# Context keys turned by DMA, pieces in a new order, and the remainder's P times V products stacked into two

## The chip, the cores and the metric

The kernel runs on one core of one Trainium2 chip. The metric is the device time of one execution in microseconds (us).

## The reference

Four residual steps on x (4 batches of 256 rows and 256 columns), each on the layer norm of x. The first is a cross-attention and nearly all of the time goes there:

```python
q = rms_norm((x @ wq).reshape(B, L, 16, 128), q_norm_w)
k = rms_norm((x @ wk).reshape(B, L, 4, 128), k_norm_w)
v = (x @ wv).reshape(B, L, 4, 128)
k_ctx = rms_norm((ctx @ wk_ctx).reshape(B, T, 4, 128), k_norm_w)   # T = 1601
v_ctx = (ctx @ wv_ctx).reshape(B, T, 4, 128)
q = q * cos + rotate_half(q) * sin
k = k * cos + rotate_half(k) * sin
k_full, v_full = concat([k_ctx, k]), concat([v_ctx, v])            # each kv head serves 4 heads
probs = softmax(q @ k_full.T / sqrt(128) + mask)                   # causal on the own keys only
out = (probs @ v_full) @ wo
```

After it come a feed-forward step with ternary weights, a linear attention with its gate, and a mixture of eight experts of which each row takes two.

## The kernel before

After a set-up of some 103 us and a preparation of the first keys, a loop runs over 16 groups (4 batches by 4 kv heads), and a tail does the other three steps. A group is 8 units: 4 query heads by 2 tiles of 128 rows. A unit has 1729 or 1857 columns of scores, of context keys (12 tiles of 128 and a remainder of 65) and own keys (one or two tiles).

Every product is made three times in f16 (`three`): each f32 number is split into a high and a low f16 part, and high by high, low by high and high by low are added up in PSUM. In a unit PE makes the scores (L1337 to L1339, four banks of up to 512 columns), DVE takes the maximum (L1898), ACT the exponential in two halves (`pr`, L1683, and `pr_end`), ACT and POOL make the high parts `ph` (L1587, L2151), DVE and POOL the low parts `pl` (L1918, L2154), SP turns both by DMA into `pT_h` and `pT_l` (`turn`, L1248 and L1251), and PE multiplies with the values (`pv`, L1505, L1506, L1509). The scores of a unit are written to the same four banks as those of the unit before, so they wait until ACT's exponentials have read these.

Between these run the jobs for the next group, at slots that the table `JOBS_AT` gives by hand, one list per unit; job lists of an engine are done after its work of the unit. A piece projects two tiles of rows for one kv head: `q0` and `q1` (queries), `self` (own keys and values), `rem` (the remainder of the context) and `ctx` 0 to 5. PE makes it, ACT (`piece_out`) takes sums of squares, copies the key rows to `kr` or the query rows to `qr`, and writes the values' high part to `v_h`; DVE writes the low part `v_l` (L1880). POOL, by its own table `POOL_AT`, makes the scale (`rs`, L2123 and L2124) and multiplies the rows by it (L2130), and adds the rotary part (`rope`, L2138 to L2143). All pieces of a group have a row of their own in `kr`.

Keys are turned by PE, in f32 (`transpose_kq`, L1456): steps 1 to 3 four context tiles each, step 4 the remainder, step 5 the own keys. ACT reads the turned keys from PSUM, multiplies by the norm weight, which is then one number per partition (`wcol`), and writes `kT_h` (L1670); DVE writes `kT_l` (L1892). Queries have a copy to `qn_h` (ACT), a low part `qn_l` (DVE, L1885) and two DMA transposes of four tiles (`turn_queries`, L1257), which SP issues in its queue after `turn` of units 3 and 6.

What else stands in SP's queue in the loop is the loading of other weights. Waiting instructions block what is behind them on the same engine.

## Time and profile before

| | us |
|---|---|
| median of 3 runs | 1249.26 |
| lowest, highest | 1245.73, 1253.2 |
| the profiled execution | 1247.73 |
| its span | 1245.9 |
| busy in the span: PE, DVE, POOL, ACT | 1151.2, 1015.7, 839.9, 816.6 |

Each group from the second to the fifteenth takes about 56.8 us of the span; the sixteenth has no keys to make for a next one. The first exponential of the loop stands at 134.12 us, and the tail begins after 1051 us. A row of a view gives the start and the length of an instruction; matmuls overlap in such rows, so the distance between starts is what one costs.

### The profile page before, as it was taken

What the parts mean: (1) busy time and instruction counts of PE and PEld (TensorE: products, weight loads), DVE (VectorE), ACT (ScalarE), POOL (GpSimd) and SP (SyncE); (2) the same over time, 40 slices, a digit from 0 to 9 for tenths busy, and PEclk for the clock granted to TensorE, in tenths of its full rate; (3) what the DMA queues carried; (4) which work ended last, traced back from release to release, by engine and by line L of the source; (5) the groups of instructions that cost most, each with busy time, mean ns of one, the idle gap of its engine ahead of it and who ended that gap; (6) DMA issues with size and microseconds to landing.
All of it is one profiled execution on the core that took longest, in us unless ns stands there. A gap on an engine that the chain in (4) does not pass through costs nothing.

```text
span 1245.9 us, 30134 instructions
## 1 busy us (share of the span) xinstructions
PE 1151.2 (92%) x11339; PEld 884.8 (71%) x11339; DVE 1015.7 (82%) x1950; ACT 816.6 (66%) x1897; POOL 839.9 (67%) x1004
## 2 busy tenths in 40 slices
PE   4988799999999999999999999999999986668898
PEld 3876477877778787777777777778778665336556
DVE  6676788988898888988888989889888887996752
ACT  4665577777767777777777777777777644347441
POOL 4984587786969596876869696877869532761132
PEclk9989899999999999999999999999999999889899
DMA  9990568877987869698779878677787998241053
GB/s 270 282 208 26 119 149 170 155 157 169 188 171 160 164 140 170 153 198 177 148 164 156 170 142 177 140 162 153 156 171 150 185 186 247 43 73 22 1 85 85
DMA packets 603889, 188.19 MB, mean 151 GB/s; under 512 B 581312, under 2 KB 596816, under 8 KB 603488
## 3 DMA queue, kind: packets, MB, share of 16 engines
q1 hardware_dynamic: 602720, 182.85, 70.9%
q0 software_dynamic: 1024, 3.42, 1.0%
q8 instruction: 90, 1.47, 0.5%
q14 instruction: 55, 0.45, 0.1%
HBM read 32.72 MB, written 8.26 MB: 33 GB/s over the span
## 4 chain that ended last, share of the span: by engine, by line
POOL 38%; PE 32%; DVE 15%; issue 5%; DMA 4%; ACT 3%; SPq 2%; POOLq 0%; DVEq 0%; ACTq 0%
PE PS L1337 6%; PE PS L1339 6%; PE PS L1338 6%; POOL rs L2124 5%; POOL rot L2138 5%; POOL ph L2151 4%; DVE mx L1898 4%; POOL kr L2130 4%; POOL rs L2123 3%; POOL pl L2154 3%; POOL qr L2143 3%; PE PS L1509 3%; POOL rot L2142 3%; PE PS L1505 2%; PE PS L1506 2%
## 5 line engine op out<-in xcount | busy, mean ns | idle before, releaser
L1898 DVE TENSOR_REDUCE mx<-PS 128x1 f32<-128x512 f32 (+2 forms) x512 | 294.2, 619 | 103.8 <-PE PS L1339 103.4
L1505 PE MATMUL PS<-v_h,pT_h 128*128 128x129 f16 (+1 forms) x1856 | 224.8, 221 | 0.9 <-ACT o_s L1587 0.8
L1506 PE MATMUL PS<-v_l,pT_h 128*128 128x128 f16 (+1 forms) x1856 | 224.7, 220 | 0.0
L2151 POOL CAST ph<-pr_end 128x705 f16<-128x705 f32 (+1 forms) x128 | 113.4, 886 | 144.5 <-ACT pr_end L1683 144.5
L1918 DVE TENSOR_TENSOR pl<-pr,ph 128x1024 f16<-128x1024 f32 x128 | 192.1, 1501 | 0.0
L1337 PE MATMUL PS<-kT_h,qT_h 128*128 128x512 f16 (+2 forms) x512 | 181.6, 355 | 7.6 <-ACT pr L1683 6.3
L1505 PEld LDWEIGHTS PS<-v_h,pT_h 128*128 128x128 f16 (+1 forms) x1856 | 182.3, 98 | 4.2 <-DMA pT_h<-ph 0.9
L1506 PEld LDWEIGHTS PS<-v_l,pT_h 128*128 128x128 f16 (+1 forms) x1856 | 182.4, 98 | 2.5
L1339 PE MATMUL PS<-kT_h,qT_l 128*128 128x512 f16 (+2 forms) x512 | 180.8, 353 | 0.0
L1338 PE MATMUL PS<-kT_l,qT_h 128*128 128x512 f16 (+2 forms) x512 | 180.8, 353 | 0.0
L1683 ACT ACTIVATE pr<-PS,nb 128x1024 f32<-128x1024 f32 x128 | 143.8, 1123 | 54.7 <-DVE nb L1906 54.7
L1653 ACT ACTIVATE sq<-PS 128x128 bf16<-128x128 f32 (+1 forms) x368 | 99.5, 287 | 81.7 <-PE PS L1339 81.3
L1509 PE MATMUL PS<-v_h,pT_l 128*128 128x129 f16 (+1 forms) x1856 | 130.4, 221 | 11.4 <-DMA pT_l<-pl 11.2
L1587 ACT ACTIVATE ph<-pr 128x1024 f16<-128x1024 f32 x128 | 136.4, 1065 | 0.0
L1509 PEld LDWEIGHTS PS<-v_h,pT_l 128*128 128x128 f16 (+1 forms) x1856 | 113.6, 98 | 13.5 <-DMA pT_l<-pl 13.5
L1587 ACT ACTIVATE o_s<-PS,rden 128x128 f32<-128x128 f32 x128 | 48.6, 380 | 111.3 <-DVE rden L1939 111.2
L1683 ACT ACTIVATE pr_end<-PS,nb 128x705 f32<-128x705 f32 (+1 forms) x128 | 117.1, 915 | 0.3 <-DVE pl L1918 0.3
L2154 POOL TENSOR_TENSOR pl<-pr_end,ph 128x193 f16<-128x193 f32 (+1 forms) x128 | 102.0, 797 | 19.8 <-POOL ph L2151 1.0
L1337 PE MATMUL PS<-wc_h,ctx 128*128 128x256 f16 (+1 forms) x416 | 113.8, 274 | 0.5 <-DVE v_l L1880 0.5
L1338 PE MATMUL PS<-wc_l,ctx 128*128 128x256 f16 (+1 forms) x416 | 113.7, 273 | 0.0
L1339 PE MATMUL PS<-wc_h,ctx 128*128 128x256 f16 (+1 forms) x416 | 113.6, 273 | 0.0
L2124 POOL TENSOR_TENSOR rs<-rs,mhalf 128x4 f32<-128x4 f32 (+1 forms) x97 | 101.7, 1048 | 7.6
(291 smaller groups left out, 2907.5 us busy)
## 6 DMA issues: line engine op xcount, KB each, us to landing
stage<-in_ctxT SPq DMA_DIRECT2D x8, 800.5 KB, 8.2
weights_kept<-relay SPq DMA_DIRECT2D x30, 128.0 KB, 2.3
ctx_kept<-ctx SPq DMA_DIRECT2D x4, 800.5 KB, 10.7
ctx<-ctx_kept SPq DMA_DIRECT2D x8, 400.2 KB, 4.2
relay<-in_w_lanes SPq DMA_DIRECT2D x14, 204.9 KB, 3.6
stage<-in_wq SPq DMA_DIRECT2D x4, 512.0 KB, 4.8
relay<-in_wo SPq DMA_DIRECT2D x4, 512.0 KB, 4.2
pT_h<-ph SPq DMA_TRANSPOSE x128, 3.8
```

The costliest lines, as they stand in the source:

```text
L1337: mm(o, ah, bh, start=start, stop=False)
L1338: mm(o, ah, bl, start=False, stop=False)
L1339: return mm(o, al, bh, start=False, stop=stop)
L1505: mm(PS[:, OB, 0:DH + 1], pT_h[0:rows, slot, t, :], v_h[0:rows, par, v, :], start=t == 0, stop=False)
L1506: mm(PS[:, OB, 0:DH], pT_h[0:rows, slot, t, :], v_l[0:rows, par, v, :], start=False, stop=False)
L1509: last = mm(PS[:, OB, 0:DH + 1], pT_l[0:rows, slot, t, :], v_h[0:rows, par, v, :], start=False, stop=t == len(tiles) - 1)
L1587: copy = lambda o, i, scale=1.0: act.activation(o, i, ACT.Copy, scale=scale)
L1683: act.activation(o, i, ACT.Exp, bias=nb[:, slot:slot + 1], scale=SCALE).then_inc(exp_done, 1)
L1898: dve.reduce_max(mx[:, c:c + 1], PS[:, c, 0:cols(u % LT, c)], AX_X).then_inc(mx_part, 1)
L1918: dve.tensor_tensor(pl[:, slot, at], src, ph[:, slot, at], ALU.subtract).then_inc(p_lo_made, 1)
L2124: last = pool.tensor_tensor(rs[:, 0:n], rs[:, 0:n], mhalf[:, 0:n], ALU.pow)
L2151: pool.tensor_copy(ph[:, slot, HALF:LAST + w], pr_end[:, 0:BANK + w]).then_inc(pool_hi, 1)
```

## The change

Context keys are no longer turned on PE. POOL multiplies the key rows by the norm weight (`wrow`, all partitions the same row) and by the scale; ACT copies four tiles to `kn_h`, DVE writes `kn_l`, and SP issues two DMA transposes of four tiles into `kT_h` and `kT_l` (new jobs `("k", 1)` to `("k", 3)`), after `turn` of units 3, 4 and 5; the queries' pairs go behind units 1 and 6. `kn_h` and `kn_l` exist once, so ACT's copy of a key step waits for the landing of the step before (`turned_k`). The rows in `kr` become a ring of 8 slots for the 12 context tiles, so a piece waits until the low part that still reads its slots is made (`rows_free`). The remainder and the own keys are still turned by PE, now in slot 5.

The pieces have a new order (`q0`, `q1`, `ctx` 0 to 5, `self`, `rem`), the tables of jobs and of POOL are written anew, and pieces 0 and 1 are made one group further ahead. The preparation follows the same new order.

In `pv` the remainder has 65 rows out of 128. Rows 65 to 127 of its tile in `v_h` now hold the first 63 rows of its low part, and its tile in `v_l` the high rows and the last 2 low rows. P's high part has its first 63 remainder columns repeated behind it, its low part the last 2. So two products stand for three. Three small DMAs per group move the value rows; POOL makes the repeated columns with two small casts per unit. The rope has three operations in place of four, and the scale is written over the sums (`ss`), without `rs`.

```diff
-PIECES = ["q0", "q1", "self", "rem"] + [("ctx", i) for i in range((CT - 1) // 2)]
+PIECES = ["q0", "q1"] + [("ctx", i) for i in range((CT - 1) // 2)] + ["self", "rem"]
-           [("piece", 5), ("q", 0), ("piece", 6)],
+           [("piece", 5), ("k", 1), ("piece", 6)],
...
+            if isinstance(kind, str):
+                return 0
+            return (halves_done(("k", 3), g - 1), halves_done(("k", 2), g - 1), halves_done(("k", 1), g))[kind[1] // 2]
...
                 wait(sp, pv_done, n - 1)
                 sp.dma_start_transpose(pT_h[:, slot, 0:w, :], ph[:, slot, 0:w * P]).then_inc(turned_hi[slot], 16)
...
+            def stack_low(g):
+
+                par = g % 2
+                sp.wait_ge(vs_lo, v_done(PIECES.index("rem"), g))
+                sp.dma_start(v_h[CREM:P, par, REM, 0:DH], v_l[0:SPARE, par, REM, 0:DH]).then_inc(rem_moved, 16)
+                sp.dma_start(v_l[CREM:STACK, par, REM, 0:DH], v_l[SPARE:CREM, par, REM, 0:DH]).then_inc(rem_moved, 16)
+
+            def stack_high(g):
+                par = g % 2
+                sp.wait_ge(rem_moved, 48 * g + 32)
+                sp.dma_start(v_l[0:CREM, par, REM, :], v_h[0:CREM, par, REM, :]).then_inc(rem_moved, 16)
...
+            def turn_keys(s, g):
+                par = g % 2
+                sp.wait_ge(q_lo, halves_done(("k", s), g))
+                for t, rows in ((kT_h, kn_h), (kT_l, kn_l)):
+                    sp.dma_start_transpose(t[:, par, (s - 1) * BANK:s * BANK].rearrange("p (t n) -> p t n", n=P), rows[:, :])\
+                      .then_inc(turned_k, 16)
...
-                if q:
-                    wait(act, q_lo, g * LT + int(kind[1]) - LT + 1)
+                wait(act, q_lo, rows_free(p, g))
...
+            def k_hi_part(s, g, par, bank=None):
+                act.wait_ge(pc_norm, pieces_done(PIECES.index(("ctx", 2 * s - 1)), g))
+                wait(act, turned_k, 32 * (3 * g + s - 1))
+                copy(kn_h[:, :], key_rows(s)).then_inc(q_hi, 1)
...
+            def k_lo_part(s, g, par, bank=None):
+                dve.wait_ge(q_hi, halves_done(("k", s), g))
+                dve.tensor_tensor(kn_l[:, :], key_rows(s), kn_h[:, :], ALU.subtract).then_inc(q_lo, 1)
...
+                if PIECES[ps[0]][0] == "ctx":
+                    pool.tensor_tensor(v, v, wrow[:, :].unsqueeze(1).broadcast_to([P, n, DH]), ALU.mult).then_inc(pool_step, 1)
...
                 pool.tensor_copy(ph[:, slot, HALF:LAST + w], pr_end[:, 0:BANK + w]).then_inc(pool_hi, 1)
+                pool.tensor_copy(ph[:, slot, LAST + w:LAST + w + SPARE], pr_end[:, rem:rem + SPARE]).then_inc(pool_hi, 1)
                 wait(pool, turned_lo[slot], 16 * (n // 2))
-                pool.wait_ge(pool_hi, n + 1)
+                pool.wait_ge(pool_hi, 2 * n + 2)
+                pool.tensor_copy(pl[:, slot, LAST + w:LAST + w + STACK - CREM], pr_end[:, rem + SPARE:BANK + w])\
+                    .then_inc(pool_lo, 1)
```

ACT in slot 2 of the first group of the loop, before: piece 5 (squares, key rows, value rows), the queries' copy, piece 6, a weight copy, the exponential of unit 4.

```order
L1653 ACTIVATE sq,ss<-PS 128x128 [waits pc_mm,pc_copy,pc_norm]
L1653 ACTIVATE sq,ss<-PS 128x128
L1587 ACTIVATE kr<-PS 128x256
L1587 ACTIVATE v_h<-PS 128x2x128
L1587 ACTIVATE qn_h<-qr 128x512 [waits turned_q1,rope_done]
L1653 ACTIVATE sq,ss<-PS 128x128 [waits pc_mm,pc_copy,pc_norm]
L1653 ACTIVATE sq,ss<-PS 128x128
L1587 ACTIVATE kr<-PS 128x256
L1587 ACTIVATE v_h<-PS 128x2x128
L1587 ACTIVATE wo_h<-relay 128x1024 [waits pw_in]
L1683 ACTIVATE pr<-PS,nb 128x1024 [waits p_lo_made,nb_done]
```

After:

```order
L1731 ACTIVATE sq,ss<-PS 128x128 [waits q_lo,pc_mm,pc_copy,pc_norm]
L1731 ACTIVATE sq,ss<-PS 128x128
L1666 ACTIVATE kr<-PS 128x256
L1666 ACTIVATE v_h<-PS 128x2x128
L1666 ACTIVATE kn_h<-kr 128x512 [waits turned_k,pc_norm]
L1731 ACTIVATE sq,ss<-PS 128x128 [waits q_lo,pc_mm,pc_copy,pc_norm]
L1731 ACTIVATE sq,ss<-PS 128x128
L1666 ACTIVATE kr<-PS 128x256
L1666 ACTIVATE v_h<-PS 128x2x128
L1666 ACTIVATE wo_h<-relay 128x1024 [waits pw_in]
L1766 ACTIVATE pr<-PS,nb 128x1024 [waits p_lo_made,nb_done]
```

The copy in the middle now reads context keys and waits for the turn of an earlier step; both pieces wait for low parts that DVE makes (`q_lo`), which the key pieces did not before.

PE around slot 5 of the third group, before: the end of P times V, the transposes of key step 1, and the scores of the next unit.

```order
L1506 MATMUL PS<-v_l,pT_h 128x128
L1505 MATMUL PS<-v_h,pT_h 128x129
L1506 MATMUL PS<-v_l,pT_h 128x128
L1509 MATMUL PS<-v_h,pT_l 128x129 x14
L1456 MATMUL PS<-ident,kr 128x128 x4
L1337 MATMUL PS<-kT_h,qT_h 128x512
L1338 MATMUL PS<-kT_l,qT_h 128x512
```

After: the end of P times V at the same unit.

```order
L1580 MATMUL PS<-v_h,pT_h 128x129
L1581 MATMUL PS<-v_l,pT_h 128x128
L1583 MATMUL PS<-v_h,pT_h 128x129
L1586 MATMUL PS<-v_h,pT_l 128x129 x13
L1588 MATMUL PS<-v_l,pT_l 128x129
L1413 MATMUL PS<-wsf_h,xT_h 128x512
L1414 MATMUL PS<-wsf_l,xT_h 128x512
```

The four transposes are gone from there, and piece 0's product (`wsf`, `xT`) is ahead of the next scores; eight more transposes, which stood behind those scores, are gone as well; the products of `pT_l` are one fewer with `v_h`, the last one reads `v_l`, and the remainder has one product with `pT_h`.

SP in a group, from `turn` of unit 4 on, before:

```order
L1248 DMA_TRANSPOSE pT_h<-ph 128x14x128 [waits pv_done,pool_hi,p_hi_made]
L1251 DMA_TRANSPOSE pT_l<-pl 128x14x128 [waits pool_lo,p_lo_made]
L1248 DMA_TRANSPOSE pT_h<-ph 128x15x128 [waits pv_done,pool_hi,p_hi_made]
L1251 DMA_TRANSPOSE pT_l<-pl 128x15x128 [waits pool_lo,p_lo_made]
L1248 DMA_TRANSPOSE pT_h<-ph 128x14x128 [waits pv_done,pool_hi,p_hi_made]
L1251 DMA_TRANSPOSE pT_l<-pl 128x14x128 [waits pool_lo,p_lo_made]
L1257 DMA_TRANSPOSE qT_h<-qn_h 128x4x128 [waits q_lo]
L1257 DMA_TRANSPOSE qT_l<-qn_l 128x4x128
L1248 DMA_TRANSPOSE pT_h<-ph 128x15x128 [waits pv_done,pool_hi,p_hi_made]
L1251 DMA_TRANSPOSE pT_l<-pl 128x15x128 [waits pool_lo,p_lo_made]
```

SP in a group after, from `turn` of unit 3 to `turn` of unit 5:

```order
L1295 DMA_TRANSPOSE pT_h<-ph 128x15x128 [waits pv_done,pool_hi,p_hi_made]
L1298 DMA_TRANSPOSE pT_l<-pl 128x15x128 [waits pool_lo,p_lo_made]
L1322 DMA_TRANSPOSE kT_h<-kn_h 128x4x128 [waits q_lo]
L1322 DMA_TRANSPOSE kT_l<-kn_l 128x4x128
L1344 DMA relay<-in_e_gate 128x512 [waits lane_sum]
L1295 DMA_TRANSPOSE pT_h<-ph 128x14x128 [waits pv_done,pool_hi,p_hi_made]
L1298 DMA_TRANSPOSE pT_l<-pl 128x14x128 [waits pool_lo,p_lo_made]
L1322 DMA_TRANSPOSE kT_h<-kn_h 128x4x128 [waits q_lo]
L1322 DMA_TRANSPOSE kT_l<-kn_l 128x4x128
L1295 DMA_TRANSPOSE pT_h<-ph 128x15x128 [waits pv_done,pool_hi,p_hi_made]
L1298 DMA_TRANSPOSE pT_l<-pl 128x15x128 [waits pool_lo,p_lo_made]
```

Two key transposes now stand behind each of three turns of P, where a pair of queries stood behind two of them in each group.

## Rows read from the trace of the kernel before

**Rows 1.** The page: the chain that ended last, share of the span by engine.

```profile
POOL 38%; PE 32%; DVE 15%; issue 5%; DMA 4%; ACT 3%; SPq 2%; POOLq 0%; DVEq 0%; ACTq 0%
```

**Rows 2.** Windows, one group: us; busy us (x instructions) of engines; PEclk; DMA share; GB/s.

```profile
578.54:635.38 56.84, 56.47 (x601) 44.40 (x602) 49.30 (x94) 41.55 (x108) 44.20 (x55) 1.00 0.77 158
```

**Rows 3.** Timeline of PE: start us, us, engine, line, operation, tiles, count [idle <-releaser].

```profile
578.54 0.63 PE L1456 MATMUL PS<-ident,kr 128*128 128x128 f32 x4 [0.22 <-POOL kr L2130]
579.00 0.22 PE L1505 MATMUL PS<-v_h,pT_h 128*128 128x129 f16 x1
...
580.65 0.22 PE L1506 MATMUL PS<-v_l,pT_h 65*128 65x128 f16 x1
580.70 1.04 PE L1509 MATMUL PS<-v_h,pT_l 128*128 128x129 f16 x15
```

**Rows 4.** PE's waits from 200 to 1100 us: total us, times, longest us.

```profile
PE PS L1509 <- DMA pT_l<-pl: 8.0, 7, 2.6
```

**Rows 5.** Timeline of ACT, the same group, columns as before.

```profile
615.64 0.28 ACT L1653 ACTIVATE sq<-PS 128x128 bf16<-128x128 f32 x1 [1.64 <-PE PS L1339]
...
616.68 1.13 ACT L1683 ACTIVATE pr<-PS,nb 128x1024 f32<-128x1024 f32 x1
...
620.22 1.05 ACT L1587 ACTIVATE ph<-pr 128x1024 f16<-128x1024 f32 x1
```

**Rows 6.** Timeline of DVE, the same group.

```profile
616.29 1.41 DVE L1918 TENSOR_TENSOR pl<-pr,ph 128x1024 f16<-128x1024 f32 x1
617.63 0.68 DVE L1885 TENSOR_TENSOR qn_l<-qr,qn_h 128x512 f16<-128x512 f32 x1
```

**Rows 7.** Timeline of PE, the first scores behind unit 4's exponential.

```profile
619.08 0.38 PE L1337 MATMUL PS<-kT_h,qT_h 128*128 128x512 f16 x1
```

**Rows 8.** Timeline of SP, the DMA issues of the same stretch.

```profile
617.74 1.51 SPq L1251 DMA_TRANSPOSE pT_l<-pl  x1
...
620.63 1.26 SPq L1257 DMA_TRANSPOSE qT_l<-qn_l  x1
```

**Rows 9.** The tile qT_l: from issue of its 32 transposes to landing.

```profile
DMA to landing us min/median/max: 2.5/2.5/5.3
```

**Rows 10.** Timeline of POOL, the group before and this one.

```profile
563.12 0.77 POOL L2151 CAST ph<-pr_end 128x705 f16<-128x705 f32 x1
...
564.54 0.72 POOL L2138 TENSOR_TENSOR rot<-kr,tab 128x256 f32<-128x256 f32 x1
565.35 0.46 POOL L2139 TENSOR_TENSOR rot<-kr,tab 128x128 f32<-128x128 f32 x1
...
592.66 0.20 POOL L2123 TENSOR_TENSOR rs<-ss,eps_rms 128x4 f32<-128x4 f32 x1 [2.60 <-ACT qr L1587]
...
601.08 1.52 POOL L2138 TENSOR_TENSOR rot<-qr,tab 128x256 f32<-128x256 f32 x1
...
616.59 1.17 POOL L2123 TENSOR_TENSOR rs<-ss,eps_rms 128x3 f32<-128x3 f32 x1
617.84 1.20 POOL L2124 TENSOR_TENSOR rs<-rs,mhalf 128x3 f32<-128x3 f32 x1
619.18 0.83 POOL L2130 TENSOR_TENSOR kr<-kr,rs 128x384 f32<-128x384 f32 x1
...
623.13 1.06 POOL L2143 TENSOR_TENSOR kr<-rot 128x256 f32<-128x256 f32 x1
...
634.20 1.04 POOL L2130 TENSOR_TENSOR kr<-kr,rs 128x512 f32<-128x512 f32 x1
```

**Rows 11.** The chain that ended last, before the loop: start us, us, what.

```profile
117.14 0.42 DVE kr L2041
...
131.46 2.26 DVE mx L1898 x4
```

**Rows 12.** The chain that ended last, in the same group.

```profile
595.83 1.29 POOL ph L2151
...
634.20 1.04 POOL kr L2130
```

More of the change, by code:

```diff
@@ L277, in build @@
         qn_l = sm("qn_l", [P, BANK], F16)
-        kT_h = sm("kT_h", [P, 2, KEY_COLS], F16)
-        kT_l = sm("kT_l", [P, 2, KEY_COLS], F16)
+        kn_h = sm("kn_h", [P, BANK], F16)
+        kn_l = sm("kn_l", [P, BANK], F16)
+        kT_h = sm("kT_h", [P, 2, KEY_ROOM], F16)
+        kT_l = sm("kT_l", [P, 2, KEY_ROOM], F16)
         qT_h = sm("qT_h", [P, 2, UNITS, P], F16)
@@ L560, in target @@
                 return g - 1
-            return g + 2 if job == ("piece", 0) else g + 1
+            return g + 2 if job in NEXT else g + 1
         def runs(job, g):
@@ L609, in kq_done @@
         def kq_done(steps, g):
-            return g * KQ_STEPS + max(KQ_AT[s] for s in steps) + 1
+            return g * len(KQ) + max(KQ.index(s) for s in steps) + 1
         def v_done(p, g):
@@ L1307, in _ @@
             wo_load(1)
-            for lt in range(LT):
-                turn_queries(lt, 0)
+            turn_queries(0, 0)
+            for t in (1, 2, 3):
+                turn_keys(t, 0)
+            stack_low(0)
+            turn_queries(1, 0)
+            stack_high(0)
             wo_load(2)
@@ L2058, in _ @@
                     wo_lo_part(1)
-                to = 1 if n == len(PREP_JOBS) - 1 else 0
+                to = prep_group(n)
                 kinds[kind](i, to, to, prep_bank(n))
-                while kind == "piece" and todo and (isinstance(todo[0], str) or todo[0] < i):
-                    e = todo.pop(0)
+                for e in PREP_NORM.get((kind, i), []) if to == 0 else []:
                     rope(e) if isinstance(e, str) else norm(e)
-                if kind == "piece" and i == NP - 1:
-                    for e in todo:
-                        rope(e) if isinstance(e, str) else norm(e)
             for c in range(CHUNKS):
@@ L2193, in _ @@
             pool.wait_ge(made_const, 2)
-            for ps in PREP_SCALES:
-                pieces(ps, 0, True)
+            for ps in SCALES:
+                scales(ps, 0).then_inc(rs_made, 1)
+            pieces((0,), 1)
+            rope("q00", 1)
             split_last(0, 0)
-            pieces((0,), 1)
+            rope("q01", 1)
+            pieces((1,), 1)
             row_scales, tail = tail_pool(pool, step)
```

236 lines of the change are left out of this document (136 added, 100 removed).

## Prediction

> **What bounds the kernel now.** I read the shares of the chain that ended last first, then the busy time in one group of the loop, then the PE rows and the chain inside that group. The chain puts 38% on POOL and 32% on PE [rows 1]; taken alone this says that POOL is the bound. The window of a group says otherwise: in 56.84 us PE is busy 56.47, DVE 49.30, POOL 44.20, ACT 41.55 [rows 2]. PE's rows confirm it, since the ends of matmuls are modelled but their starts are not: 30 matmuls of the high part of P times V start between 579.00 and 580.70, one every 57 ns, and nothing stands still between them [rows 3]. The largest of PE's waits from 200 to 1100 us is 8.0 us for pT_l [rows 4]. So PE is the bound, with hardly any room, and POOL is the engine that feeds it just in time: the transposes at 578.54 start 0.22 us late because of POOL [rows 3]. Work taken from PE is worth its full length as long as nothing else is late; the question is what then comes late.
>
> **What the change takes from PE.** Four f32 transposes of one key step stand from 578.54 to 579.00, 0.46 us [rows 3]. Three steps go per group: 1.38 us. One of the three products of the remainder goes per unit: 8 times 57 ns [rows 3] is 0.45 us. Together 1.83 us of each group. About 0.25 us of waiting goes with them (the 0.22 before the first step [rows 3] and a little before the second). That alone would make a group 56.84 - 1.83 - 0.25 = 54.75 us.
>
> Here a page speaks about the price. Four transposes cost PE 115 ns each in the row [rows 3]. The Trainium skill, VectorE: DVE Perf Modes, The three transpose paths, gives 390 ns for a 128x128 bf16 transpose on TensorE and 1309 ns by DMA. By an estimate from its 390 ns PE would get back 12 x 0.39 = 4.7 us a group and not 1.38, and the whole time would come out about 50 us lower than my sum. The row measures this kernel's own transposes, so the row decides. Its rule to use TensorE where PSUM will do speaks against the change.
>
> **New wait 1: piece 6 behind k1 (ACT).** In slot 2 ACT does piece 5, a copy of 512 columns, piece 6, and then the exponential of unit 4. The copy was q0's and is now k1's. Piece 6 used to start when PE had its product, at 615.64; then came 1.04 us of its work, and the exponential at 616.68 [rows 5]. Now its key rows are those that k1 reads, so it waits until DVE has made k1's low part. DVE does that at the place of q0's low part, which here ran behind the P low part and took from 617.63 to 618.31 [rows 6]. So piece 6 starts at about 618.36 and the exponential at 619.40 instead of 616.68. It takes 1.13 us [rows 5] and ends at 620.53. PE's next scores, which write the banks that it reads, started at 619.08 [rows 7]: PE stands 1.45 us. Between 1.2 (DVE's part a little earlier, since its work on the old keys from PSUM is gone) and 1.9. Queued behind the wait on ACT are the exponential and the scaling of the output; PE waits for the first.
>
> **New wait 2: k3 behind the landing of k2 (ACT and SP).** kn_h and kn_l exist once, so k3's copy waits until both of k2's transposes have landed. The nearest case is the queries' pair: the P low part ended at 617.70, SP issued pT_l at 617.74, then qT_h, and qT_l at 620.63 [rows 6, 8], which lands 2.5 us later in the median and at most 5.3 [rows 9], at 623.1. k2's pair goes behind the P of the next unit, about 7.1 us (a group's eighth, [rows 2]) later: 630.2. ACT has finished the P copy of that unit at 621.27 + 7.1 = 628.4 [rows 5] and piece 8 (1.04 us as above) at 629.4, so it stands 0.8 us. Then come k3 (0.7, as DVE's part of the same columns [rows 6]), piece 9 (under 1 us) and q1 (0.7): about 632.5. The exponential behind them was due at 616.68 + 14.2 = 630.9 and has 1.27 us to spare (617.81 to 619.08, [rows 5, 7]). PE stands 0.3 us at the median landing and 3.0 at the slowest. The queue gets 24 tiles per group on top of P's 14 or 15, twice per unit, so I take 0.6.
>
> **New wait 3: the last keys (POOL).** The remainder's and the own keys are still turned on PE, in slot 5, and their pieces 8 and 9 come from ACT in slot 4, about 631.7. POOL needs scale, power and product, 1.17 + 1.20 + 0.83 = 3.2 us where blocked and 0.20 + 1.20 + 0.83 = 2.2 where not, then the rope in three operations, 0.72 + 0.72 + 1.06 = 2.5 [rows 10]; with them one split of P lies in its queue. That ends between 636.4 and 638.9; PE asks at about 637 plus what wait 2 cost. So 0 to 1.4 us, I take 0.5.
>
> A group then takes 54.75 + 1.45 + 0.6 + 0.5 = 57.3 us, 0.46 more than now. Fifteen groups make keys for a next one: +7 us.
>
> **POOL's load.** Three products of 128x512 by the norm row at the 1.04 us of a product of that size [rows 10], 3.1; sixteen small casts per group, of 63 and 2 columns, between 0.20 (the least row of 4 columns) and 0.77 (the cast of 705) [rows 10], nearest to 0.20, so 3.2; five ropes with one operation of 0.72 in place of two of 0.46 [rows 10], -0.9. Together 44.2 + 5.4 = 49.6 us, and some 3.5 us of small gaps between dependent operations, as between 617.84 + 1.20 and 619.18 [rows 10]. That leaves POOL 4 us of a group. I cost this at nothing, as the three waits give POOL that time; if they don't come, POOL is next (rival B).
>
> **The rest.** ACT's key copies and DVE's low parts change place and source but not number, except that the low parts now read two tensors in SBUF. SP issues six more transposes of about 1.3 us each [rows 8] and three small moves per group, some 10 us of a queue that runs beside everything; the moves of value rows have two units until the next group's P times V needs them, so nothing.
>
> **The start.** Before the loop, k1, k2 and k3 must follow each other through the one kn buffer: copy 0.7, low part 0.7, issue of the first transpose 1.3, the second's 2.5 to landing [rows 6, 8, 9], with semaphores 5.4 us each, 16.2 for three. The first context keys can be scaled at the place that the own keys had, 117.14 + 0.42 [rows 11], and be copied from about 119; k3 lands at 135, the scores that need it end at about 136.5 instead of 131.46 [rows 11]. With the doubt on where ACT and DVE put k1: +6 us, from 3 to 9.
>
> **Sum.** The profiled execution took 1247.7 us; 1247.7 + 7 + 6 = 1260.7. The median of the runs shown is 1.5 above it, so 1262.
>
> **Rivals.**
> A, the waits are covered: DVE's part of k1 comes sooner than q0's did, as DVE has less to do between. It decides from the point where that part ends 1.15 us earlier in the group than 618.31 [rows 6], which leaves 0.3 of wait 1's 1.45, with wait 2 at the median landing and no wait 3. Then a group takes 54.75 + 0.6 = 55.35: -1.5 x 15 = -22, +4 at the start: 1231. For it: DVE and ACT have 7.5 and 15 us of idle time in a group [rows 2], and DVE's work between two units can slide. Against it: the wait stands directly between two exponentials, and DVE has no free time just there (617.63 follows 616.29 + 1.41 at once [rows 6]). This is the case on the other side.
>
> B, POOL is the bound. POOL's operation on three or four columns takes 0.20 alone and 1.17 while DVE subtracts two SBUF tensors at 616.29, and the rope product 0.72 or 1.52 [rows 6, 10]. The three key low parts add 2 us of such DVE work per group, so 49.6 + 3.5 + 2 = 55 and up to 56.6 with the order of its queue. The waits 1 to 3 then lie inside POOL's time instead of behind it: 56.6 a group, -4 + 6, so 1251. For it: the chain runs through POOL for the 39 us before the next group's key transposes, from 595.83 to 635.24 [rows 12]. Against it: two of the new waits don't depend on POOL. The Trainium skill, SBUF — State Buffer, Who interferes with whom, states that a VectorE instruction with two SBUF inputs and a GpSimd one that reads SBUF exclude each other; the rows just named agree.
>
> C, late landings: each pair lands 5.3 us after issue [rows 9], as POOL's and SP's order now puts 24 more tiles beside P's 14 to 15. Wait 2 is 3.0 in each group: 54.75 + 1.45 + 3.0 + 0.5 = 59.7, +43, +6 at the start: 1298.
>
> That the change doesn't do what it says is no rival: the order shows no key transposes of steps 1 to 3 on PE and one product less in each unit.
>
> **How the numbers follow.** The sum as worked out 0.52, A 0.18, B 0.19, C 0.11. The forecast's own range, with the ends of its terms, is 1248 to 1280. From it the range goes down to 1236, which takes in B and the upper half of A's neighbourhood, and up to 1290, short of C. What a measurement can tell from no change is 0.5%, 1243 to 1255.5. Faster: A and a small part of B, 0.19. Same: most of B and the lower end of the forecast, 0.24. Slower: the rest, 0.57.
>
> **What would show it.** In the changed profile: PE without f32 transposes of 128 rows except the own keys' two; on ACT in slot 2 an idle stretch before piece 6 that ends on DVE's kn_l, followed by an idle PE before the scores of about 1.4 us; before k3 an idle stretch that ends on the landing of kT; PE's busy time in a group near 54.6 and a group at 57.3; POOL near 50; the first exponential 3 to 9 us later than now. I am wrong if PE stays without idle time (A), if the idle time on PE ends on POOL's operations (B), or if the landings take over 4 us (C).

## The result and the profile after

The changed kernel takes 1348.51 us in the median of 4 runs (1341.81 to 1354.74), the kernel before 1251.23 beside it: 1.078 times as long, with an interval from 1.072 to 1.085. The forecast was 1262 with a range to 1290. The sign was right; the size was missed by 86 us.

Where the 101 us between the two spans (1245.9 and 1346.9) are, by the starts of the first exponential and of DVE's last operation of a group (`rden`):

| stretch | before, us | after, us |
|---|---|---|
| to the first exponential | 134.12 | 140.82 |
| to the end of the first group | 64.3 | 71.5 |
| groups two to fifteen | 795.94 | 882.83 |
| last group | 57.4 | 56.9 |
| tail | 194.2 | 194.9 |

Nearly all is in the groups: 63.06 us each on average in place of 56.85. The page of the changed kernel, busy time and the chain that ended last (the view of [rows 1]):

```profile
PE 1150.5 (85%) x11019; PEld 864.6 (64%) x11019; DVE 1038.6 (77%) x1950; ACT 813.0 (60%) x1897; POOL 935.1 (69%) x1231
...
PE 31%; DVE 18%; SPq 16%; DMA 10%; POOL 7%; ACT 5%; issue 4%; ACTq 0%; POOLq 0%; DVEq 0%
```

PE is busy 85% of the span and not 92%. In the chain POOL went from 38% to 7%, SP's queue from 2% to 16% and DMA from 4% to 10%. Windows over two groups, columns as in [rows 2]:

```profile
386.20:447.30 61.10, 55.68 (x586) 42.66 (x584) 51.04 (x95) 41.40 (x106) 49.26 (x69) 1.00 0.95 160
447.30:508.20 60.90, 55.85 (x564) 41.72 (x562) 49.73 (x93) 40.85 (x106) 51.02 (x68) 0.97 0.84 160
```

PE is busy 0.7 us less per group than in [rows 2], in groups that are 4 us longer. POOL has 49 to 51 us. The second of the two shows a granted clock of 0.97.

The waits of PE from 212 to 1095 us, the fourteen groups (the view of [rows 4]):

```profile
PE PS L1413 <- ACT pr L1766: 44.0, 27, 4.0
PE PS L1580 <- DMA pT_h<-ph: 21.6, 14, 3.5
PE PS L1586 <- DMA pT_l<-pl: 8.1, 15, 1.3
PE PS L1528 <- POOL kr L2224: 6.2, 12, 1.1
```

Some PE records are missing from a trace, so a wait list is a sample. A full account per group comes from the starts of PE's rows: each shape has its usual distance between starts (129 columns 58 ns, 512 columns 216 ns, f32 transposes 115 ns); what goes beyond it is a stall, and rows at twice the distance are rows at half clock. Summed over the groups two to fifteen and divided by 14:

| us per group | before | after |
|---|---|---|
| PE's rows at their usual distance | 56.08 | 54.28 |
| stall ahead of the scores behind the exponential of unit 4 | 0 | 2.18 |
| stall ahead of the scores behind the exponential of unit 6 | 0 | 1.28 |
| stall ahead of key transposes on PE | 0.44 | 0.84 |
| stalls ahead of P times V, for pT_h | 0 | 1.73 |
| the same, for pT_l | 0.22 | 0.80 |
| other stalls | 0.11 | 0.46 |
| rows at half clock | 0 | 1.49 |
| group | 56.85 | 63.06 |

PE got 1.80 us back, as the prediction had it (1.83). The first two waits that it named are there. The chain in one group shows both (start us, us, what):

```profile
422.02 1.75 DVE pl L2009
423.76 0.61 DVE kn_l L1976
424.53 0.63 ACT sq L1731 x4
...
425.71 1.01 ACT pr L1766
426.77 0.39 PE PS L1413
...
432.83 1.52 SPq L1298
434.40 1.81 SPq L1322
436.26 2.54 DMA kT_l<-kn_l
438.89 0.06 ACT kn_h L1666
```

From 422.02 it runs through DVE's P low part, key step 1's low part, piece 6's squares, the exponential and the scores, as worked out from [rows 5 to 7]; ACT was idle for 4.96 us before 424.53. From 432.83 it runs through SP's issue of pT_l, of the keys' two transposes, the landing 2.54 us later, and ACT's copy of key step 3 at 438.89. ACT's waits from 200 to 1150 us:

```profile
ACT sq L1731 <- DVE kn_l L1976: 62.6, 13, 5.0
...
ACT kn_h L1666 <- DMA kT_l<-kn_l: 43.9, 26, 6.1
```

What the prediction had at nothing is the late P. SP's queue around unit 7 (the view of [rows 8]):

```profile
386.81 2.77 SPq L1298 DMA_TRANSPOSE pT_l<-pl  x1
389.62 1.26 SPq L1316 DMA_TRANSPOSE qT_h<-qn_h  x1
390.93 1.26 SPq L1316 DMA_TRANSPOSE qT_l<-qn_l  x1
392.24 0.78 SPq L1304 DMA_DIRECT2D v_h<-v_l  x1
393.07 0.64 SPq L1305 DMA_DIRECT2D v_l<-v_l  x1
393.83 1.66 SPq L1295 DMA_TRANSPOSE pT_h<-ph  x1
395.59 2.38 SPq L1298 DMA_TRANSPOSE pT_l<-pl  x1
```

The queries' pair stood between these two turns of P in the kernel before as well. New are the two moves of value rows, and the turns themselves take longer: the issue of pT_h has a median of 1.66 us and that of pT_l one of 1.83, before 1.53 and 1.52. From the issue of unit 6's pT_l to that of unit 7's pT_h 7.0 us pass here; in the median of the fourteen groups it is 6.7 us, before 4.7. Over the groups SP is busy 84% of the time, before 62%. Of the 2.53 us per group that PE stands for P, 2.1 are ahead of unit 7.

### The profile page after: what moved, and what is told of

Same layout as the page of the kernel before. It is cut to its first block, busy times and chain, and to the rows that moved or that the text cites. A ratio compares the mean times of both kernels' runs of the same rounds, so it can differ in the third digit from the quotient of the medians.

```text
span 1346.9 us, 29890 instructions
## 1 busy us (share of the span) xinstructions
PE 1150.5 (85%) x11019; PEld 864.6 (64%) x11019; DVE 1038.6 (77%) x1950; ACT 813.0 (60%) x1897; POOL 935.1 (69%) x1231
## 4 chain that ended last, share of the span: by engine, by line
PE 31%; DVE 18%; SPq 16%; DMA 10%; POOL 7%; ACT 5%; issue 4%; ACTq 0%; POOLq 0%; DVEq 0%
PE PS L1413 6%; PE PS L1415 6%; PE PS L1414 6%; DVE pl L2009 5%; DVE mx L1989 5%; SPq L1298 5%; DMA pT_l<-pl 5%; SPq L1295 4%; DMA kT_l<-kn_l 3%; SPq L1316 3%; PE PS L1586 3%; SPq L1322 2%; PE PS L1580 2%; PE PS L1581 2%; DMA pT_h<-ph 2%
## 5 line engine op out<-in xcount | busy, mean ns | idle before, releaser
L1580 PE MATMUL PS<-v_h,pT_h 128*128 128x129 f16 x1728 | 215.4, 223 | 25.2 <-DMA pT_h<-ph 23.7
L1581 PE MATMUL PS<-v_l,pT_h 128*128 128x128 f16 x1728 | 215.3, 222 | 0.0
L1580 PEld LDWEIGHTS PS<-v_h,pT_h 128*128 128x128 f16 x1728 | 170.4, 99 | 30.3 <-DMA pT_h<-ph 29.4
L1414 PE MATMUL PS<-kT_l,qT_h 128*128 128x512 f16 (+2 forms) x512 | 186.4, 364 | 0.0
L2009 DVE TENSOR_TENSOR pl<-pr,ph 128x1024 f16<-128x1024 f32 x128 | 182.3, 1424 | 0.0
L1581 PEld LDWEIGHTS PS<-v_l,pT_h 128*128 128x128 f16 x1728 | 171.3, 99 | 1.1
L1586 PE MATMUL PS<-v_h,pT_l 128*128 128x129 f16 x1728 | 124.9, 223 | 16.8 <-DMA pT_l<-pl 16.6
L1413 PEld LDWEIGHTS PS<-kT_h,qT_h 128*128 128x128 f16 x512 | 51.2, 100 | 122.9 <-ACT pr L1766 67.3
L1586 PEld LDWEIGHTS PS<-v_h,pT_l 128*128 128x128 f16 x1728 | 107.5, 99 | 21.8 <-DMA pT_l<-pl 21.4
L2208 POOL TENSOR_TENSOR ss<-ss,eps_rms 128x4 f32<-128x4 f32 x96 | 53.1, 553 | 90.1 <-ACT kr L1666 72.4
```

The costliest lines, as they stand in the source:

```text
L1413: mm(o, ah, bh, start=start, stop=False)
L1414: mm(o, ah, bl, start=False, stop=False)
L1580: mm(PS[:, OB, 0:DH + 1], pT_h[:, slot, t, :], v_h[:, par, v, :], start=t == 0, stop=False)
L1581: mm(PS[:, OB, 0:DH], pT_h[:, slot, t, :], v_l[:, par, v, 0:DH], start=False, stop=False)
L1586: mm(PS[:, OB, 0:DH + 1], pT_l[:, slot, t, :], v_h[:, par, v, :], start=False, stop=False)
L2009: dve.tensor_tensor(pl[:, slot, at], src, ph[:, slot, at], ALU.subtract).then_inc(p_lo_made, 1)
```

## Experiments

Theory 1 was the prediction's: two waits on ACT hold PE. Theory 2: SP's queue and what lands through it hold PE, and ACT's waits are only the first to show. Theory 3, the place of P in SBUF, and theory 4, POOL's load, came up on the way. The kernel before was run beside each set; its medians lie between 1248.96 and 1249.92.

| run | median, us | against before (interval) |
|---|---|---|
| e1 twelve slots | 1332.51 | 1.067 (1.063 to 1.070) |
| e2 two pairs of half buffers | 1338.32 | 1.071 (1.067 to 1.076) |
| e3 both | 1320.77 | 1.058 (1.054 to 1.063) |
| e4 before, stacking alone | 1277.99 | 1.023 (1.019 to 1.026) |
| e5 before, P 64 bytes off | 1255.67 | 1.007 (1.004 to 1.009) |
| e6 changed, P on 256 | 1328.48 | 1.065 (1.062 to 1.068) |
| e7 stacking alone, P on 256 | 1281.08 | 1.026 (1.022 to 1.030) |
| e8 e3 with P on 256 | 1272.73 | 1.021 (1.018 to 1.024) |
| e9 keys alone, mended | 1253.46 | 1.003 (1.001 to 1.005) |
| e10 e7 without casts | 1254.06 | 1.004 (1.002 to 1.006) |
| e11 before, sources 64 off | 1258.98 | 1.007 (1.005 to 1.010) |
| e12 before, destinations 64 off | 1252.32 | 1.001 (0.999 to 1.003) |
| e13 e8, casts on ACT | 1274.71 | 1.019 (1.017 to 1.021) |
| e14 e13, norm row on DVE | 1258.26 | 1.006 (1.004 to 1.009) |
| e15 e9, norm row on DVE | 1245.72 | 0.996 (0.994 to 0.998) |
| e16 e14, moves on ACT | 1244.67 | 0.996 (0.994 to 0.999) |
| e17 e16, casts on POOL | 1243.05 | 0.996 (0.993 to 0.998) |

### The two waits on ACT: e1, e2, e3

e1 gives the key rows twelve slots. The own keys and the remainder take those of key step 1.

```diff
-KR_RING = 8
-KR_SELF = KR_RING
+KR_RING = 12
+KR_SELF = 0
...
-            return (halves_done(("k", 3), g - 1), halves_done(("k", 2), g - 1), halves_done(("k", 1), g))[kind[1] // 2]
+            return halves_done(("k", kind[1] // 2 + 1), g - 1)
```

> The changed kernel with twelve key-row slots in place of eight (the own keys and the remainder take the slots of key step 1; the squares' unused output is int8 to make room), so that piece 6 no longer waits for key step 1's low part of the same group. Theory 1, waits on ACT: PE's stall of 2.2 us per group before the scores behind the exponential of unit 4 goes, and with it about 1 us of half clock that follows long stalls: 3.2 us in 15 groups, 1348 - 48 = about 1300. Theory 2, SP's queue: the P transposes are late anyway and the stall turns up before P times V: not below 1335.

Measured: 1332.5, a gain of 16 us and not 48. The stall behind the exponential of unit 4 went from 2.18 to 0.04 us per group, as theory 1 said. But the one behind unit 6 rose from 1.28 to 2.42, those before P times V from 2.53 to 3.03, and the first exponential starts 4.5 us later (145.31). Theory 2 was nearer, with its 1335 or more.

e2 lets all five turns of a group take two pairs of buffers in turn.

```diff
-        qn_h = sm("qn_h", [P, BANK], F16)
-        qn_l = sm("qn_l", [P, BANK], F16)
-        kn_h = sm("kn_h", [P, BANK], F16)
-        kn_l = sm("kn_l", [P, BANK], F16)
+        qn_h = sm("qn_h", [P, 2, BANK], F16)
+        qn_l = sm("qn_l", [P, 2, BANK], F16)
...
-                wait(act, turned_k, 32 * (3 * g + s - 1))
-                copy(kn_h[:, :], key_rows(s)).then_inc(q_hi, 1)
+                n = halves_done(("k", s), g) - 1
+                wait(act, turned_q[n % 2], 32 * (n // 2))
+                copy(qn_h[:, n % 2, :], key_rows(s)).then_inc(q_hi, 1)
```

> The changed kernel with the four half buffers (queries' and keys', high and low) used as two pairs in turn by all five turns of a group, so that a key step waits for the landing of the last turn but one, not of the last. Theory 1, waits on ACT: the stall of 1.3 us per group before the scores behind the exponential of unit 6 goes: 15 x 1.3 = 19, about 1329, and the start is some 4 us shorter: 1325. Theory 2, SP's queue: the stall moves to P times V: 1340 or more.

Measured: 1338.3. The stall behind unit 6 went to 0.36, those before P times V rose from 2.53 to 3.85. The first exponential starts at 137.90 in place of 140.82. The gain is 10 us, less than the 23 of theory 1 and a little more than the 8 of theory 2.

e3 is both edits.

```diff
-KR_RING = 8
+KR_RING = 12
...
+        qn_h = sm("qn_h", [P, 2, BANK], F16)
```

> Both of the two edits before. Theory 1: 2.2 + 1.3 us of stalls and most of the 1.5 us of half clock go from 15 groups: 1348 - 70 = about 1278, and what is left is late P (2.5 us per group) and the last keys (0.8). Theory 2: above 1320, with the stalls before P times V grown.

Measured: 1320.8. Both edits together are worth 28 us of the 97. The stalls for P are now the largest, 4.25 us per group. The stall behind unit 4 is gone, the one behind unit 6 is not: 1.46 us per group are left. As all five turns now share the buffers, ACT's copy of the second half of the queries waits for the landing of key step 2, in all fourteen groups (ACT's timeline of e3, and its waits from 212 to 1010 us):

```profile
486.17 0.63 ACT L1668 ACTIVATE qn_h<-qr 128x512 f16<-128x512 f32 x1 [1.39 <-DMA kT_l<-qn_l]
```

```profile
ACT qn_h L1668 <- DMA kT_l<-qn_l: 30.1, 13, 5.9
```

So the edits shorten wait 2 and hand it to another copy. Theory 1 names real waits and not the size; theory 2's 1320 came close.

### The stacking alone, and the place of P: e4 to e8, e11, e12

e4 is the kernel before with the hunks of `pv`, `stack_low`, `stack_high` and `split_last` of the change, and nothing on keys.

```diff
                     if u in (3, 6) and not last:
                         turn_queries(u // 3 - 1, g + 1)
+                    if u == 6 and not last:
+                        stack_low(g + 1)
+                    if u == 7 and not last:
+                        stack_high(g + 1)
```

> The kernel before with only the second part of the change: the remainder's three products as two, the three moves of value rows by SP (after the turns of units 6 and 7) and the two small casts on POOL; keys are still turned on PE and the pieces have their old order. Theory 1: PE gets 0.45 us per group back and SP's queue, at 62%, hides the moves: 1251 - 7 = 1244. Theory 2, the moves in SP's queue make P late in unit 7 by themselves: 1.7 to 2.5 us per group more, 1270 to 1285.

Measured: 1278.0, so the half of the change that was to give 7 us costs 29, as much as theory 2 had. Per group PE stands 1.67 us for P and 1.09 ahead of the key transposes, before 0.22 and 0.44. But the trace showed something that neither theory had: every turn of P landed late, also in units without a move. The page's list of DMA issues has the median time to landing in its last column; before, e4, changed:

```profile
pT_h<-ph SPq DMA_TRANSPOSE x128, 3.8
```

```profile
pT_h<-ph SPq DMA_TRANSPOSE x128, 4.6
```

```profile
pT_h<-ph SPq DMA_TRANSPOSE x128, 4.5
```

These transposes are the same in all three. What differs is where the tiles stand: `v_l` grew by one column per tile, 60 bytes in all, and everything allocated behind it moved. `ph`, `pl`, `pT_h` and `pT_l` start on a multiple of 256 bytes in the kernel before, 64 bytes behind one in e4 and 96 behind one in the changed kernel. These places are counted from the sizes in the kernels; the traces show no addresses. A row of a transpose is 128 numbers of f16, 256 bytes. Theory 3: this is what makes P land late.

e5 moves P in the kernel before, with no other edit.

```diff
+        sm("pad", [P, 16], F32)
         ph = sm("ph", [P, 2, KEYS], F16)
```

> The kernel before with one edit: an unused tensor of 64 bytes ahead of the tiles ph, pl, pT_h and pT_l, so that they start 64 bytes behind a multiple of 256 bytes, as they do in the run with the products stacked alone (in the kernel before they start on a multiple of 256, in the changed one 96 behind it). Not an instruction differs. Theory 3, the place of P in SBUF: the rows of 256 bytes that the P transposes write and read lie across two such blocks, each transpose lands 0.8 us later (4.4 to 4.6 in place of 3.6 to 3.8), SP's issues get longer, and the time is that of the run with the stacking alone, 1275 to 1285. Theory 2, the three moves and the casts make P late: no change, 1249.

```profile
pT_h<-ph SPq DMA_TRANSPOSE x128, 4.6
```

Measured: 1255.7, 0.7% slower, with landings of 4.6 us. The landing is the whole of what e4 and the changed kernel showed; the loss is 7 us and not 28. PE's stalls for P rise from 0.22 to 0.84 us per group, so the kernel before hides most of it.

e6 puts P back on 256 in the changed kernel, by the order of two allocations.

```diff
-        kT_l = sm("kT_l", [P, 2, KEY_ROOM], F16)
...
-        pr_end = sm("pr_end", [P, BANK + span(1)], F32)
...
         pT_l = sm("pT_l", [P, 2, KT_N, P], F16)
+        kT_l = sm("kT_l", [P, 2, KEY_ROOM], F16)
+        pr_end = sm("pr_end", [P, BANK + span(1)], F32)
```

> The changed kernel with kT_l and pr_end allocated behind pT_l, so that ph, pl, pT_h and pT_l start on a multiple of 256 bytes (before: 96 behind one). Not an instruction differs. Theory 3: P lands after 3.6 to 3.8 us again, the stalls before P times V (2.5 us) and part of the waits that hang on a landing go: 1348 - 15 x 3.3 = 1298 or less. Theory 2: no change, 1348.

```profile
pT_h<-ph SPq DMA_TRANSPOSE x128, 3.8
```

Measured: 1328.5, 20 us less; SP is busy 75% in place of 84%, and the stalls before P times V fall from 2.53 to 0.96 us per group. Of the 50 us expected 30 are missing. The stall behind the exponential of unit 4 rises from 2.18 to 2.85, those ahead of the key transposes from 0.84 to 1.05, and the first exponential starts 2 us later.

e7 does the same for the stacking alone.

```diff
+        sm("pad", [P, 48], F32)
         ph = sm("ph", [P, 2, KEYS], F16)
```

> The kernel before with the stacking alone, as in the run before, and an unused tensor of 192 bytes ahead of ph (the squares' unused output is int8 to make room), so that P starts on a multiple of 256 bytes. Theory 3: the loss of 28 us goes and the saved product may show, 1242 to 1252. Theory 2: 1278 again.

Measured: 1281.1 against 1278.0, no gain. Theory 3 falls for the stacking alone: P lands after 3.8 us again, now 256 bytes behind its place in the kernel before, but PE waits longer for the key transposes, 1.89 us per group in place of 1.09 (see e10).

e8 is e3 with P on 256.

```diff
-KR_RING = 8
+KR_RING = 12
...
+        qn_h = sm("qn_h", [P, 2, BANK], F16)
...
+        kT_l = sm("kT_l", [P, 2, KEY_ROOM], F16)
+        pr_end = sm("pr_end", [P, BANK + span(1)], F32)
```

> Twelve slots and two pairs of half buffers, as in the run with both, and P on a multiple of 256 bytes by the same two moves in the allocation. Theory 3: of 61.4 us per group the stalls before P times V (4.2) and the half clock (0.8) go: about 56.4 and 1249 to 1255 in all. Theory 2: 1320.

Measured: 1272.7, 48 us less than e3. With the wait behind unit 4 gone and the one behind unit 6 shortened, the place of P is worth more than twice what it is in e6. The stalls for P fall from 4.25 to 1.34 us per group, the one behind unit 6 from 1.46 to 0.93. Left are 58.00 us per group: 54.26 of rows and 3.51 of stalls.

e11 and e12 tell the read side from the write side, on the kernel before (the squares' unused output is int8 in both, to make room).

```diff
+        sm("pad", [P, 16], F32)
         ph = sm("ph", [P, 2, KEYS], F16)
         pl = sm("pl", [P, 2, KEYS], F16)
+        sm("pad2", [P, 48], F32)
         pT_h = sm("pT_h", [P, 2, KT_N, P], F16)
```

> The kernel before with only the sources of the P transposes (ph, pl) 64 bytes behind a multiple of 256 and the destinations (pT_h, pT_l) on one. If the read side counts, landings of 4.4 us and 1255 to 1258; if the write side, 3.7 us and 1249.

```profile
pT_h<-ph SPq DMA_TRANSPOSE x128, 4.6
```

e12 has the pad ahead of the destinations alone.

```diff
+        sm("pad2", [P, 16], F32)
         pT_h = sm("pT_h", [P, 2, KT_N, P], F16)
```

> The kernel before with only the destinations of the P transposes (pT_h, pT_l) 64 bytes behind a multiple of 256 and the sources (ph, pl) on one. If the write side counts, landings of 4.4 us and 1255 to 1258; if the read side, 3.7 us and 1249.

```profile
pT_h<-ph SPq DMA_TRANSPOSE x128, 4.0
```

Measured: 1259.0 with the sources off, 1252.3 with the destinations off, whose interval holds no change. The shortest landing of pT_h says the same: 4.0 us with the sources off, 3.4 with the destinations off and in the kernel before. It is the read side.

### Which of the rest is POOL: e9, e10

e10 takes the two casts out of e7; PE's instructions stay, but work on zeros there.

```diff
-                pool.tensor_copy(ph[:, slot, HALF:LAST + w], pr_end[:, 0:BANK + w]).then_inc(pool_hi, 1)
-                pool.tensor_copy(ph[:, slot, LAST + w:LAST + w + SPARE], pr_end[:, rem:rem + SPARE]).then_inc(pool_hi, 1)
+                pool.tensor_copy(ph[:, slot, HALF:LAST + w], pr_end[:, 0:BANK + w]).then_inc(pool_hi, 2)
...
-                pool.tensor_copy(pl[:, slot, LAST + w:LAST + w + STACK - CREM], pr_end[:, rem + SPARE:BANK + w])\
-                    .then_inc(pool_lo, 1)
```

> The kernel before with the stacking alone and P on a multiple of 256 bytes, as in the run before, but without POOL's two small casts per unit: the repeated columns stay zero, so the remainder's products with the low value rows and of P's last two low columns are left out. The three moves by SP stay. Theory 4, POOL: the casts (5 us of POOL per group on a chain that ends in the key transposes) were the whole loss, and the time is 1244 to 1250. Theory 2, the moves in SP's queue: 1270 to 1280 as with the casts.

PE's waits from 200 to 1010 us, first e7, then e10:

```profile
PE PS L1479 <- POOL kr L2162: 23.0, 19, 2.0
```

```profile
PE PS L1479 <- POOL kr L2162: 7.9, 10, 1.1
```

Measured: 1254.1 against 1281.1. The sixteen casts of a group cost 27 us on the kernel before: its key transposes hang on the end of POOL's chain [rows 12], and e10's wait for POOL is a third of e7's. e10 stands 4 us above the kernel before, although PE's rows are 0.4 us per group shorter, so by an estimate from these two the moves cost some 10 us there.

e9 is the other half of the change alone, with the slots, the buffers and P's place mended; the stacking is taken back to three products, with no casts and no moves.

```diff
-                    if u == 6 and not last:
-                        stack_low(g + 1)
-                    if u == 7 and not last:
-                        stack_high(g + 1)
...
-                pool.tensor_copy(ph[:, slot, LAST + w:LAST + w + SPARE], pr_end[:, rem:rem + SPARE]).then_inc(pool_hi, 1)
```

> Keys by DMA with the new order, without the stacking (three products of the remainder, no casts, no moves), with twelve slots, two pairs of half buffers and P on a multiple of 256 bytes. Theory 4, POOL is what is left: without the sixteen casts POOL has 5 us less per group, the stalls before the last keys (1.0) and half of those before P times V go: 58.0 + 0.45 - 1.7 = 56.7 us per group, some 1255 in all with the longer start. Theory 2, SP's queue is what is left: it has three moves less (2.4 us) of 46 and only the stall in unit 7 goes, 1265.

Measured: 1253.5, with 56.94 us per group. Against the kernel before that is 0.3% slower (0.1 to 0.5). The groups are as long as before (56.85); what is lost is in the start, where the first exponential comes 5.4 us later (139.52). So with these three mended the keys by DMA cost nothing in the groups and give nothing either: 54.61 us of rows, 2.10 of stalls, of which 0.83 ahead of the scores behind unit 6 and 0.57 ahead of the last keys. The stalls for P are 0.43 us per group, before 0.22: the six key transposes in SP's queue cost little.

### What holds the mended kernel: e13 to e17

Between e8 (1273) and e9 (1253) stands the stacking. e13 gives the casts to ACT, the first ahead of its copy of `ph`, the second behind it.

```diff
+                copy(ph[:, slot, LAST + w:LAST + w + SPARE], pr_end[:, rem:rem + SPARE]).then_inc(p_hi_made, 1)
                 copy(ph[:, slot, 0:HALF], pr[:, slot, :]).then_inc(p_hi_made, 1)
+                wait(act, turned_lo[slot], 16 * (n // 2))
+                copy(pl[:, slot, LAST + w:LAST + w + STACK - CREM], pr_end[:, rem + SPARE:BANK + w]).then_inc(p_hi_made, 1)
```

> The run with slots, half buffers and P's place mended, and the two small casts per unit done by ACT around its copy of ph in place of POOL. Theory 4, POOL: its queue is some 5 us per group shorter, the stalls before the last keys (1.0) and most of those before P times V (1.3) go: 58.0 - 2 = 56.0 per group, 1240 to 1247. Theory 2, SP's moves: 1270.

Measured: 1274.7, no change. Here the casts are not it, unlike in e10; theory 4 falls in this form.

e14 also moves the product by the norm row from POOL to DVE, piece by piece.

```diff
+                        r = piece_rows(p)
+                        dve.tensor_tensor(r, r, wrow[:, :].unsqueeze(1).broadcast_to([P, n, DH]), ALU.mult).then_inc(kw_done, 1)
...
-                    pool.tensor_tensor(v, v, wrow[:, :].unsqueeze(1).broadcast_to([P, n, DH]), ALU.mult).then_inc(pool_step, 1)
```

> As the run before, and the products of the key rows by the norm row done by DVE piece by piece, ahead of its low part of the values, in place of POOL. Theory 4: POOL is off the path altogether; PE's work is 54.3 per group, and with 1 us of stalls left 55.3: 1232 to 1240. If DVE is next, since it has some 2.4 us more of 50 and its maxima and low parts lie between two exponentials: 1245 to 1260.

Measured: 1258.3, 16 us less. Of these 4.5 are in the start (first exponential at 137.60 and not 142.06), the rest in the groups. POOL's rows in groups show what went: first the changed kernel, then e8 (mean ns after the busy time).

```profile
L2206 POOL TENSOR_TENSOR kr<-kr,wrow 128x512 f32<-128x512 f32 x42 | 57.0, 1357 | 5.5 <-ACT kr L1666 5.5
...
L2234 POOL CAST ph<-pr_end 128x63 f16<-128x63 f32 x112 | 28.8, 257 | 0.0
L2237 POOL CAST pl<-pr_end 128x2 f16<-128x2 f32 x112 | 27.8, 248 | 15.9 <-POOL ph L2234 1.7
```

```profile
L2211 POOL TENSOR_TENSOR kr<-kr,wrow 128x512 f32<-128x512 f32 x42 | 75.3, 1792 | 4.5 <-ACT kr L1668 4.4
```

The product of 512 columns was priced at 1.04 us; it took 1357 ns on average in the changed kernel and 1792 in e8. The casts took 257 and 248 ns. The stall ahead of the last keys fell from 0.88 (e13) to 0.22 us per group. Left are 1.17 us per group ahead of P times V of unit 7.

e15 does the same to e9.

```diff
+                        dve.tensor_tensor(r, r, wrow[:, :].unsqueeze(1).broadcast_to([P, n, DH]), ALU.mult).then_inc(kw_done, 1)
...
-                    pool.tensor_tensor(v, v, wrow[:, :].unsqueeze(1).broadcast_to([P, n, DH]), ALU.mult).then_inc(pool_step, 1)
```

> Keys by DMA alone (no stacking), with slots, half buffers and P's place mended, and the products by the norm row on DVE in place of POOL. Theory 4: the stall before the last keys (0.6) and some of that behind key step 3 (0.8) go: 56.9 - 1 = 55.9, 1238 to 1243. If DVE is next: 1253 or more.

Measured: 1245.7, faster than the kernel before by 0.4% (0.2 to 0.6). SP is busy 45.0 of 56.5 us per group here, 9.6 us more than before, and PE's stalls for P are 0.77 us.

e16 is e14 with the moves issued by ACT, behind its jobs of slots 6 and 7.

```diff
-                    if u == 6 and not last:
-                        stack_low(g + 1)
-                    if u == 7 and not last:
-                        stack_high(g + 1)
...
+                    if u == 6 and not last:
+                        stack_low_act(g + 1)
+                    if u == 7 and not last:
+                        stack_high_act(g + 1)
```

> As e14 (slots, half buffers and P's place mended, casts on ACT, norm row on DVE), with the three moves of value rows in the loop issued by ACT after the jobs of slots 6 and 7 in place of SP. If SP's queue is the cause (theory 2), the stalls before P times V of unit 7 (1.2 us per group) go: 57.4 - 1.1 = 56.3, 1240 to 1246. If the moves cost by their transfers or by ACT's issues, 1256 or more.

PE's waits from 200 to 1010 us, first e14, then e16:

```profile
PE PS L1584 <- DMA pT_h<-ph: 7.9, 11, 1.4
```

```profile
PE PS L1580 <- DMA pT_h<-ph: 2.4, 3, 1.7
```

Measured: 1244.7, 14 us less than e14. The stalls ahead of unit 7 fall from 1.17 to 0.36 us per group. The moves are still made, by another queue. So what they cost in this kernel comes from standing ahead of a turn of P in SP's queue.

e17 puts the casts back on POOL.

```diff
-                copy(ph[:, slot, LAST + w:LAST + w + SPARE], pr_end[:, rem:rem + SPARE]).then_inc(p_hi_made, 1)
+                pool.tensor_copy(ph[:, slot, LAST + w:LAST + w + SPARE], pr_end[:, rem:rem + SPARE]).then_inc(pool_hi, 1)
```

> As e16 with the two small casts per unit on POOL, as in the change. If POOL has room once the norm row is off it, the same as e16 within 4 us or, as ACT is shorter, a little less; if POOL's casts count, 1255 to 1265.

Measured: 1243.1, 0.45% faster than the kernel before (0.2 to 0.7), and the same as e16. This is the whole change, with twelve slots, two pairs of half buffers, P on 256 bytes, the norm row on DVE and the moves on ACT: five edits that together take 105 us off it.

## Why the prediction missed the size

A group became 63.06 us and not 57.3. The account above gives the 5.8 us between them: 2.53 for P, which the prediction had at nothing; 1.49 of half clock, which is not in its sum; and 0.73, 0.68 and 0.34 by which waits 1 to 3 were too small. Fifteen such groups are the 86 us that were missed. The rest of a group, 54.74 us, is the forecast's 54.75.

- **What PE gets back: right.** 1.83 us per group forecast, 1.80 by PE's rows. The start: +6 forecast, +6.7 measured.
- **Wait 1: there, too small.** 1.45 forecast, 2.18 measured; e1 shows the cause. In the chain above DVE's P low part takes 1.75 us and not the 1.41 of [rows 6], and from the end of key step 1's low part (424.37) to PE's scores 2.4 us pass and not the 2.2 of the working. The remaining 0.2 was not settled.
- **Wait 2: there, too small.** 0.6 forecast, 1.28 measured; e2 shows the cause. The measured value lies between the two ends (0.3 and 3.0), the choice was too near the lower: in the chain above 6.0 us pass from the issue of pT_l (432.83) to the keys' landing (438.80), priced at 5.4 from [rows 8, 9].
- **Wait 3: there.** 0.5 forecast, 0.84 measured.
- **SP's queue: the step that failed.** "SP issues six more transposes of about 1.3 us each [rows 8] and three small moves per group, some 10 us of a queue that runs beside everything" put it at nothing. By SP's rows (62% of 56.85 us before, 84% of 63.06 after) the queue got 17.4 us per group, and PE stood 2.5 us per group for P. The 10 us were the right load: with P on 256 bytes (e6) it is 10.9, and the other 6.5 are issues that take longer with P off it. The six key transposes cost little: with P on 256 and without the moves PE stands 0.43 (e9) or 0.77 us (e15) per group for P, before 0.22. What cost is that P lands later, and that the moves stand ahead of the turn of unit 7: 14 us from e14 to e16.
- **The place of P in SBUF: not in the prediction at all.** The diff's `v_l` of `DH + 1` columns, with the other sizes that it changes, moves P off 256 bytes. That is 20 us of the changed kernel by itself (e6) and 48 once wait 1 is gone and wait 2 is shorter (e3 against e8). No rival had it. Rival C priced late landings of the keys' pairs at 5.3 us; these land after 2.5 us in the median, as the forecast took it (`kT_l` in the changed kernel), and what lands late is P.
- **The half clock: not in the prediction.** 1.49 us per group of rows at twice their usual distance, behind some of the long stalls.
- **POOL: the condition was right, a price was not.** Its load was close (49.6 us per group forecast, 49.2 measured). The prediction had POOL as next if the waits don't come. In the changed kernel they came, and POOL's share of the chain fell to 7%; with wait 1 gone and wait 2 shorter the norm row is worth 16 us (e13 against e14), and the casts cost 27 on the kernel before (e7 against e10). The price of 1.04 us is the row of another product of that size, by the scale; the product by the norm row takes at least 1.26 us.
- **Sizes don't add up.** One by one on the changed kernel, the slots gave 16 us, the buffers 10 and P's place 20, 46 in sum; all three together give 76 (e8). The norm row then gave 16 and the moves 14, each with what was left from the step before.

The Trainium skill, VectorE: DVE Perf Modes, The three transpose paths, with its 390 ns per transpose on TensorE, would have made the gain 4.7 us per group by the prediction's estimate. In e9, where only the twelve transposes are gone, PE's rows fell by 1.47 us per group, near the 1.38 from [rows 3], so the row was the better price.

The product by the norm row takes 1.28 us on average in the 19 cases of 48 of the changed kernel that overlap no low-part subtraction of DVE, and 1.44 in the others; in e8 it is 1.27 in 4 cases and 1.82 in 44. This fits the rule of the Trainium skill, SBUF — State Buffer, Who interferes with whom, that a VectorE instruction with two SBUF inputs and a GpSimd one that reads SBUF exclude each other.

## What to carry to other kernels

A tile that grows by a column moves everything allocated behind it: before pricing a change, look at where the sources of DMA transposes start, and keep them on a multiple of 256 bytes. Where PE is full, the busy share of a queue does not price an addition to it. Here six more transposes, some 8 us of the queue per group, cost 0.2 to 0.6 us of stalls for P (e9, e15), and three moves of 2.4 us together cost 14 us in fifteen groups, 0.9 us a group. Ask what stands between two transfers that PE waits for. And when one wait is taken away, measure again before the next is priced: here part of a mended wait turned up at the next one (e1, e6), and P's place was worth 20 us before the other two edits and 48 behind them.
